# V copied by ScalarE in the prologue, idle matmuls at the start, earlier weight loads, other banks and halves

## The edit

The first x tile is loaded in two halves. The prologue's weight loads are issued after earlier x tiles. The copies of V of group 0 out of PSUM go to ScalarE. TensorE multiplies the identity with constants 12 times ahead of the first transposes and 24, 16 and 8 times after those of tiles 0, 1 and 2, into bank 5, and nobody reads the result. `h2_turn(0)` uses banks 4 and 5 in place of 0 and 1. The part of the output projection that fills gaps in the attention (`gen_o`) starts with four chunks of one bank, then four of the other. The last tile's last pass is done in two halves of 256 columns.

```diff
     def load_x(self, t):
...
+        n = 2 if t == 0 else 1
+        self.x_part[t] = [self.q.dma(
+            "Y", self.xin[t % 4][:, D // n * i:D // n * (i + 1)],
+            self.d["x"][t][:, D // n * i:D // n * (i + 1)], w)
+            for i in range(n)]
+        self.x_in[t] = self.x_part[t][-1]
...
     def x_stats(self, t):
...
+        part = self.x_part[t]
+        ta = self.stats(st, [(x[:, 512 * j:512 * j + 512],
+                              [part[j * len(part) // 4]])
                              for j in range(4)], mv)
...
     def gen_v(self, g, t0, n):
...
-        ev = self.q.do("V", lambda e: e.tensor_copy(dst, src),
-                       [t, free, self.ones_tok])
+        if g > 0:
+            ev = self.q.do("V", lambda e: e.tensor_copy(dst, src),
+                           [t, free, self.ones_tok])
+        else:
+            ev = self.q.do("S", lambda e: e.copy(dst, src),
+                           [t, self.ones_tok])
...
     def gen_o(self):
...
-        for kc in self.o_done:
-            for c in (2, 3):
...
+        c0 = self.ring[self.ring_at % 2] - 4
+        c1 = 5 - c0
+        order = [(kc, c0) for kc in range(4)] + [(kc, c1) for kc in range(4)]
+        order += [(kc, c) for kc in self.o_done[4:] for c in (c0, c1)]
+        for kc, c in order:
...
     def prologue(self):
...
-        for key, t in ((("v", 0, 0), 1), (("v", 0, 1), 2), (("k", 0), 3),
-                       (("q", 0), r.Q0 and 8 or 4), ("gate", r.Q0 and 9 or 5),
+        for key, t in ((("v", 0, 0), r.Q0 and 2), (("v", 0, 1), r.Q0 and 2),
+                       (("k", 0), r.Q0 and 3 or 1), (("q", 0), r.Q0 and 8 or 2),
+                       ("gate", r.Q0 and 9 or 5),
...
+        warm = {0: 24, 1: 16, 2: 8}
...
+        weights(0)
         self.x_stats(0)
         self.x_norm(0)
         self.scale(0)
         self.x_stats(1)
         self.x_norm(1)
+        for _ in range(12):
+            self.mm(self.bank(5, 256), k["idn"], k["cb"][:, 0:256], True, True,
+                    [self.k_tok])
         for t in range(r.NK):
             self.back(t)
...
+            for _ in range(warm.get(t, 0)):
+                self.mm(self.bank(5, 256), k["idn"], k["cb"][:, 0:256], True,
+                        True, [self.k_tok])
...
     def out_proj(self):
...
-                    self.h2_turn(0)
+                    self.h2_turn(0, 4)
...
-                self.h2_turn(t - 1)
+                self.h2_turn(t - 1, 4 * ((t - 1) % 2))
...
-    def h2_turn(self, t):
+    def h2_turn(self, t, sb):
...
-        sb = 4 * (t % 2)
...
     def last_pass(self, bank0):
...
+            cut = 512 if t < r.NQ - 1 else 256
+            tks = []
+            for h in range(512 // cut):
+                b = (bank0 + t + h) % 8
+                for i in range(ITN):
...
+                    tk = self.mm(self.bank(b)[:, 0:cut], self.hdn[:, t, i, :],
+                                 self.wd[m % WES][:, 512 * (i % 2) + cut * h:]
+                                 [:, 0:cut],
+                                 i == 0, i == ITN - 1, w, tok=(i == ITN - 1))
+                tks.append((b, tk))
...
```

More of the change, by code:

```diff
@@ L189, in __init__ @@
         self.x_in, self.x_mv, self.x_cast, self.x_sq = {}, {}, {}, {}
+        self.x_part = {}
         self.h1_v, self.h1_s, self.h1_tr = {}, {}, {}
@@ L396, in load_x @@
             w.append(self.x0_half)
-        self.x_in[t] = self.q.dma("Y", self.xin[t % 4][:, :],
-                                  self.d["x"][t], w)
+        n = 2 if t == 0 else 1
[4 more added lines that the diff above has]
+        self.x_in[t] = self.x_part[t][-1]
     def x_stats(self, t):
         x, st, mv = self.xin[t % 4], self.k["st"][t % 2], self.k["mv"][t % 4]
-        ta = self.stats(st, [(x[:, 512 * j:512 * j + 512], [self.x_in[t]])
+        part = self.x_part[t]
+        ta = self.stats(st, [(x[:, 512 * j:512 * j + 512],
+                              [part[j * len(part) // 4]])
                              for j in range(4)], mv)
@@ L744, in gen_o @@
     def gen_o(self):
-        for kc in self.o_done:
-            for c in (2, 3):
[L749 to L753, removed]
+        c0 = self.ring[self.ring_at % 2] - 4
[3 more added lines that the diff above has]
+        for kc, c in order:
+            self.mm(self.bank(4 + c)[:, :], self.gat[:, kc, 128:256],
+                    self.wo_at[kc][:, 512 * c:512 * c + 512],
+                    kc == 0, False, [self.ct("wo", kc), self.gat_tok[kc]]
+                    + (self.bf[4 + c] if kc == 0 else []))
+            yield 512
     def attention(self):
@@ L1057, in ffn @@
             if n == turn_at:
-                self.h2_turn(r.NQ - 1)
+                self.h2_turn(r.NQ - 1, 0)
             self.ffn_act(i, g, ready)
@@ L1157, in last_pass @@
         for t in range(r.NQ):
[L1158 to L1164, removed]
+            cut = 512 if t < r.NQ - 1 else 256
[3 more added lines that the diff above has]
+                for i in range(ITN):
+                    m = DC * WDS + i // 2
+                    w = [self.ct("wd", m)] + (self.bf[b] if i == 0 else [])
+                    tk = self.mm(self.bank(b)[:, 0:cut], self.hdn[:, t, i, :],
[3 more added lines that the diff above has]
+                tks.append((b, tk))
             if t < r.NQ - 1:
@@ L1171, in last_pass @@
             f, mv, st = self.f[t % 2], self.k["mv"][t % 4], self.k["std"]
[L1172 to L1179, removed]
+            for h, (b, tk) in enumerate(tks):
+                c = slice(cut * h, cut * h + cut)
+                ev = q.do("V", (lambda f=f, b=b, c=c, cut=cut: lambda e: e.tensor_tensor(
+                    f[:, c], self.bank(b, cut), self.k["ds2"][:, c],
+                    ALU.mult))(),
+                    [tk, self.ds_tok[DC], self.ds_tok[DC + 1],
+                     self.f_free.get(t - 2)])
+                self.bf[b] = [ev]
+                for j in range(h, h + cut // 256):
+                    tb = q.do("V", (lambda t=t, j=j, f=f: lambda e: e.bn_stats(
+                        st[:, t, DC + j, :], f[:, 256 * j:256 * j + 256]))(),
+                        [ev])
             ta = q.do("V", (lambda t=t, mv=mv: lambda e: e.bn_aggr(
```

## The computation

```python
x = x + layernorm(attn(layernorm(x)))     # attn: q, k, v, causal softmax, av * sigmoid(q @ gate_w.T + gate_b), @ o_w.T
x = x + layernorm(ffn(layernorm(x)))      # ffn: (silu(g * gate_s) * (u * up_s)) @ down_w.T * down_s
```

## The kernel as it stood

| what | value |
| --- | --- |
| time, median of 3 | 1715.67 us (1714.37 to 1716.13) |
| profiled execution, its own time | 1717.66 us |
| its span (core 6, the slowest) | 1715.9 us |
| spans of the role A cores (0, 2, 4, 6) | 1714.6, 1712.6, 1713.4, 1715.9 us |
| spans of the role B cores (1, 3, 5, 7) | 1710.0, 1711.7, 1712.7, 1711.5 us |
| TensorE matmul busy | 1661.5 us, 97% of the span |
| VectorE, ScalarE busy | 552.1 us (32%), 369.2 us (22%) |
| core 6, 20 to 45 us: share of the DMA engines' time | 1.00 to 1.05 |
| core 6, 50 to 60 us: VectorE, ScalarE busy | 6.21, 9.25 of 10 us |
| core 7, 50 to 60 us: VectorE, ScalarE busy | 9.15, 7.63 of 10 us |
| chain that ended last: its last DMA link, `a_yb<-y_d` | from 1690.10, 8.15 us |

### Its profile

One profiled execution on the slowest core, in us unless ns is written; L12 is line 12 of the kernel. 1 busy time (PEld: TensorE's weight loads), 2 busy tenths in 40 slices (PEclk: granted clock), 3 DMA queues, 4 the chain that ended last, 5 costly groups with the idle time before them and its releaser, 6 DMA issues.

```text
span 1715.9 us, 29179 instructions; the slowest of 8 cores (1710.0 to 1715.9 us)
## 1 busy us (share of the span) xinstructions
PE 1661.5 (97%) x11759; PEld 1108.6 (65%) x11820; DVE 552.1 (32%) x1222; ACT 369.2 (22%) x617; POOL 127.6 (7%) x245
## 2 busy tenths in 40 slices
PE   3999999999999899999999999999999999999996
PEld 3677677777765445666666666666666788888742
DVE  5555565555563565111111111111111011111254
ACT  3543434444343223111111111111111000000022
POOL 0000000000000000000000000000002111111000
PEclk9999999999999999999999999999999999999998
DMA  9634333433323336344334433443346454444476
GB/s 245 116 62 87 63 64 74 89 59 62 63 38 99 123 147 163 66 74 74 63 61 74 75 62 62 74 74 62 62 74 119 85 71 71 72 72 71 78 222 196
DMA packets 44348, 153.14 MB, mean 89 GB/s; under 512 B 5168, under 2 KB 6320, under 8 KB 39600
## 3 DMA queue, kind: packets, MB, share of 16 engines
q0 software_dynamic: 34704, 102.81, 35.5%
q1 hardware_dynamic: 9504, 48.38, 8.6%
HBM read 235.09 MB, written 18.87 MB: 148 GB/s over the span
## 4 chain that ended last, share of the span: by engine, by line
PE 93%; DMA 3%; DVE 2%; issue 1%; ACT 0%; DVEq 0%; ACTq 0%; SPq 0%; POOLq 0%
PE psum L358 92%; PE psum L363 1%; DMA xin<-x_l 1%; DMA a_wb<-wq_d 1%; DVE st L388 1%; DMA a_yb<-y_d 0%; DVE a_xb L944 0%; DVE a_Bb L550 0%; DVE a_V L513 0%; DVE a_yb L1205 0%; DVE psum L631 0%; ACT a_yb L1199 0%; ACT a_absq L533 0%; DVE a_yb L1210 0%; ACT a_h1b L418 0%
## 5 line engine op out<-in xcount | busy, mean ns | idle before, releaser
L358 PE MATMUL psum<-a_h2T,a_fw 128*128 128x384 bf16 x4128 | 671.3, 326 | 0.0
L358 PEld LDWEIGHTS psum<-a_h2T,a_fw 128*128 128x128 bf16 x4128 | 403.9, 98 | 266.8
L358 PE MATMUL psum<-a_wd,a_hdn 128*128 128x256 bf16 (+1 forms) x2764 | 344.6, 288 | 0.4
L358 PEld LDWEIGHTS psum<-a_wd,a_hdn 128*128 128x128 bf16 x2772 | 271.2, 98 | 73.5
L358 PE MATMUL psum<-a_h1T,a_wb 128*128 128x384 bf16 x1536 | 292.2, 326 | 2.5 <-DMA a_wb<-wq_d 0.6
L1035 DVE SCALAR_TENSOR_TENSOR a_hdn<-psum,cf,a_sg 128x384 bf16<-128x384 f32 x132 | 81.5, 618 | 594.4 <-PE psum L358 589.6
L1026 ACT ACTIVATE a_sg<-psum,cf 128x384 bf16<-128x384 f32 x132 | 76.5, 580 | 592.5 <-PE psum L358 592.5
L358 PEld LDWEIGHTS psum<-a_h1T,a_wb 128*128 128x128 bf16 x1536 | 145.4, 98 | 85.0 <-issue 0.9
L638 ACT ACTIVATE a_P<-psum 128x512 bf16<-128x512 f32 x192 | 109.5, 570 | 236.4 <-DVE psum L631 230.8
L358 PE MATMUL psum<-a_wb,a_h1T 128*128 128x256 bf16 x1152 | 148.9, 275 | 5.5 <-DMA a_wb<-wv_d 5.5
L631 DVE TENSOR_TENSOR psum<-psum,a_Bb 128x128 f32<-128x128 f32 (+3 forms) x225 | 108.0, 480 | 59.8 <-PE psum L358 59.7
(11 more groups left out here) (84 smaller groups left out, 852.3 us busy)
## 6 DMA issues: line engine op xcount, KB each, us to landing
a_fw<-wg_d POOLq DMA_DIRECT2D x43, 512.0 KB, 5.2
a_fw<-wu_d POOLq DMA_DIRECT2D x43, 512.0 KB, 6.0
a_wd<-wd_d POOLq DMA_DIRECT2D x66, 256.0 KB, 4.1
xin<-x_l SPq DMA_DIRECT2D x9, 1024.0 KB, 13.0
a_xb<-x_l SPq DMA_DIRECT2D x9, 1024.0 KB, 5.0
y_d<-a_xb SPq DMA_DIRECT2D x9, 1024.0 KB, 3.9
a_yb<-y_d SPq DMA_DIRECT2D x9, 1024.0 KB, 7.1
a_wb<-wv_d POOLq DMA_DIRECT2D x16, 512.0 KB, 7.9
```

The lines of the kernel that those rows point to most:

```text
L358: return self.q.do("T", lambda e: e.matmul(out, lhsT, rhs, start=start, stop=stop, skip_group_check=True), waits, tok)
```

## A guess before measuring

TensorE, busy for 97% of the span, was taken to bound the kernel. Role A's 5 us at the start and 4.5 us in the output projection sum to 9.5 of 1715.7 us; predicted 1706 us, range 1701 to 1711.

## On the chip

Change in run time: -0.3%.

| what | before | after |
| --- | --- | --- |
| time, median | 1715.61 us (8 runs) | 1709.74 us (8 runs) |
| ratio, with 95% interval | | 0.997 (0.9959 to 0.998) |
| profiled execution, its own time | 1717.66 us | 1709.89 us |
| its span, slowest core | 1715.9 us (core 6, role A) | 1708.3 us (core 3, role B) |
| spans of role A cores 0, 2, 4, 6 | 1714.6, 1712.6, 1713.4, 1715.9 us | 1703.8, 1703.0, 1705.8, 1705.0 us |

The kernel is faster by 5.9 us, 0.34%. Role A fell by 9.7 us in the mean of its four spans, role B by 4.3, both in the profiled execution; over seven executions after the change the means are 1704.6 us (A) and 1706.3 us (B). The slowest core is of role B in the profiled execution and in four others of these seven.

What follows compares the result with a forecast made beforehand.

Steps and rivals of the forecast that it cites:

- 5 us at the start: Role A's prologue: earlier V weights and idle matmuls speed the first projection, and backlog before the ninth tile's transposes shrinks; 5 us.
- 4.5 us in the output projection: Output projection, tile 0's transposes in banks 4 and 5: 3.5 us less wait, 1 us from slow matmuls; both roles.
- about 3 and 4.5 us for role B: Role B: some 3 us from its VectorE-bound prologue, 4.5 us from the output projection's wait.
- this mechanism: Output projection: the matmul after tile 0's transposes waits 4.54 us for VectorE's copy; banks 4 and 5 save 3.5 us.
- The slow matmuls behind the wait: Output projection: the first matmuls after the wait for VectorE's copy are slow; removing the wait gains 1 us more.
- The gain at the start: Prologue: earlier weights, idle matmuls and less backlog gain 5 us in role A; role B's VectorE-bound prologue gives some 3.
- the backlog behind it: Prologue, from the ninth x tile's arrival (48.36) to its transposes (60.02): TensorE backlog and VectorE's 4.4 us a tile can shrink.
- losing the V copy: Prologue: the V copy, 0.36 to 0.43 us, leaves VectorE for a ScalarE that is nearly as full.
- The halved last tile: Last tile's last pass in two halves: brings nothing, since VectorE is still held up by the last y load.
- The danger named: Prologue: idle matmuls and early weights delay x tiles 1 to 3, ScalarE becomes slowest; 9 tiles lose 1 us each, 1720 us.

## Looking back

### Why the prediction was right, and where it was not

The forecast was 1706 us (1701 to 1711), faster with a chance of 0.88; the kernel takes 1709.74 us, against 1715.61 before. It was a sum of 5 us at the start and 4.5 us in the output projection for role A (the even cores), and of about 3 and 4.5 us for role B (the odd cores).

**The main cause is the bank of the output projection's first transposes.** With only these moved from banks 0 and 1 to 4 and 5, the kernel before took 1709.8 us, 6.9 us less than the kernel before on the same chip; the whole change gave 5.9 us. With all of the change but this it took 1715.0 and 1717.9 us, against 1716.75. Before, the matmuls of the next 512 columns accumulate in bank 0 and must wait until VectorE has copied the transposes out of it. VectorE works in order, and its copy stands behind the statistics of tile 1:

```profile
561.32 2.35 DVE L944 SCALAR_TENSOR_TENSOR a_xb<-psum,mv,a_xb 128x2048 f32<-128x2048 f32 x1
...
563.77 2.47 DVE L388 BATCH_NORM_STATS2 st<-a_xb 128x6 f32<-128x512 f32 x4
...
567.50 0.68 DVE L983 COPY a_h2T<-psum 128x1024 bf16<-128x1024 bf16 x1
```

(Timeline of core 6 before.) The transposes were over at 563.8 us and the copy at 568.2. In banks 4 and 5 nothing needs that copy soon; the transposes wait only for the first of these three operations, which reads banks 4 to 7 (a wait of 0.93 us on core 6). The forecast named this mechanism and got its wait right: 3.5 us forecast, and 3.8 measured (the 4.7 us that filling the wait could not win back, less the new wait of 0.9).

**The slow matmuls behind the wait were mis-sized.** They were put at 1 us. When idle matmuls filled the wait and nothing else was changed, the time between the transposes of tile 0 and those of tile 1 came to 12.5 us on every core, in place of 14.2 to 15.3, so they cost 1.7 to 2.8 us. The granted clock was 0.50 (1.2 GHz) in the 4 us from 568 to 572 us on core 6, behind the idle wait, and 1.00 (2.4 GHz) there with the wait filled. The Trainium skill, page "TensorE: Matmul & The Clock Gate", section "What's actually happening", says that the array's clock is halved by default and that activity releases it; the two traces agree, with a granted clock of 0.50 and 8 matmuls in the 4 us behind the idle wait, and 1.00 and 20 matmuls behind the filled one. In all the banks gave 6.5 us to role A and 5.3 to role B, where 4.5 was forecast for both.

**The gain at the start failed, and is the step that made the forecast too low.** It was put at 5 us for role A and 3 for role B. Measured, role A's prologue ended 1.0 us sooner and role B's 2.5 us later. These are single executions; over three traces with the whole start of before (72.3 us for A, 105.8 for B) and three with the whole start of the change (72.0 and 107.3), A gains 0.4 us and B loses 1.6. In role A the first projection did start sooner (27.3 us against 32.1, mean of four cores), and ran in 1.9 to 2.4 us in place of 3.6. But from there to the end of the prologue it is 44.2 us against 40.4: the DMA engines were full before (a share of 1.00 to 1.05 from 20 to 45 us), so weights that come sooner push x tiles back. On core 6 the first V weights landed at 20.5 us in place of 25.4, and the fifth and sixth x tile at 31.8 and 37.6 in place of 26.3 and 32.7; the ninth came as before (47.6 against 47.8). Before, VectorE had the fifth tile early and then stood 6.44 us for the V copy behind the late projection, so that the sixth tile's statistics (second line) began at 37.42:

```profile
35.96 0.43 DVE L513 CAST a_V<-psum 128x256 bf16<-128x256 f32 x1 [6.44 <-PE psum L358]
...
37.42 2.46 DVE L388 BATCH_NORM_STATS2 st<-xin 128x6 f32<-128x512 f32 x4
```

After, it waits for x instead, and the sixth tile begins no sooner (the fifth and sixth tile's statistics):

```profile
31.85 2.47 DVE L389 BATCH_NORM_STATS2 st<-xin 128x6 f32<-128x512 f32 x4 [2.98 <-DMA xin<-x_l]
...
37.66 2.47 DVE L389 BATCH_NORM_STATS2 st<-xin 128x6 f32<-128x512 f32 x4 [1.40 <-DMA xin<-x_l]
```

The forecast had said that the ninth tile would hardly come sooner (48.36 and 48.12 us), and took 5 us from the backlog behind it all the same, which didn't shrink: 11.7 us from that tile to its transposes before, 11.5 after. On core 6, between 50 and 60 us, VectorE's busy time fell from 6.21 to 4.62 us and ScalarE's stayed full (9.25 and 9.36), and the ninth tile's transposes now wait 1.12 us for a V copy on ScalarE. With all of the new start except role A's earlier weight loads, role A's prologue took 73.9 us, 1.6 more than with the old start, so by these single traces most of what the earlier loads win (about 2 us) is spent by the rest: idle matmuls, halved first tile and V copy on ScalarE; which of them costs it was not separated. In role B, three of four cores got V's weights late and their first projection waited 4.6 to 5.7 us for them, so it ran its 3.57 us again in spite of the idle matmuls; on the fourth core the wait was 0.3 us and it took 1.91. Before, with no idle matmuls, it took 3.4 to 3.6 us on all four, three of which did not wait. What delays role B is not settled: issuing its own weights at the old tile changed nothing, putting role A's back made its prologue 0.8 us shorter and its spans no shorter, and role B's mean moved by 1.6 us between two traces of the same start. The idle matmuls alone were not tried.

**In the steady part of the prologue VectorE got nothing from losing the V copy.** The forecast counted its 0.36 to 0.43 us a tile as leaving VectorE. The copy had stood in a gap. Timeline of core 3 before, between the end of one tile's statistics and its reciprocal:

```profile
63.28 0.26 DVE L390 BATCH_NORM_AGGREGATE mv<-st 128x2 f32<-128x24 f32 x1
63.46 0.36 DVE L513 CAST b_V<-psum 128x256 bf16<-128x256 f32 x1
...
63.64 0.29 ACT L371 ACTIVATE mv<-mv,cf 128x1 f32<-128x1 f32 x1 [1.13 <-DVE mv L390]
...
64.03 0.16 DVE L375 RECIPROCAL mv<-mv 128x1 f32<-128x1 f32 x1 [0.21 <-ACT mv L371]
```

and after:

```profile
65.84 0.27 DVE L391 BATCH_NORM_AGGREGATE mv<-st 128x2 f32<-128x24 f32 x1
66.20 0.29 ACT L372 ACTIVATE mv<-mv,cf 128x1 f32<-128x1 f32 x1 [0.84 <-DVE mv L391]
...
66.60 0.16 DVE L376 RECIPROCAL mv<-mv 128x1 f32<-128x1 f32 x1 [0.49 <-ACT mv L372]
```

It is 0.75 us from aggregate to reciprocal before and 0.76 after: VectorE waits for ScalarE's square root there, and now does it idle. A tile takes 4.4 us in both. From the first projection to the end of the prologue role B took 74.2 us before and 74.3 after. This reading is from the two traces and not shown by a run: the copy alone was not put back.

**The halved last tile brought nothing, as forecast.** With it in one piece again, the end of the span behind the last matmul was 13.7 us in role A, against 13.8. The reason given, a VectorE held up by the last y load, holds: on core 6 after, ScalarE waited 3.05 us for that load, VectorE's last operation on the tile that it belongs to began at 1691.73, and the scaling of the first half followed at 1692.39, when the matmuls of both halves were over (1691.6).

**The sum.** Role A was forecast to fall by 9.5 us and fell by 9.7, a match by luck, for the terms are others: 6.1 from the banks (7.0 less the new 0.9 us wait), 1.0 at the start, 1.8 behind the last matmul, unforecast and with its cause open, and about 1 in the attention, where TensorE's wait of 0.9 us for ScalarE's Q copy (line 475), ahead of the first gap-filling matmul of the output projection, is gone in all five traced kernels with the new order of these matmuls and still there in those with the old. The order was not run alone. Waits of TensorE on core 6 before, 80 to 560 us (after, this line is missing):

```profile
PE psum L358 <- ACT a_qT L475: 0.9, 1, 0.9
```

Role B, forecast to fall by 7.5, fell by 4.3 (by about 5 over seven executions) and sets the time in five of them. The danger named, idle matmuls, late x tiles and a ScalarE that becomes the slowest, took back 3.8 of the 4.8 us that role A's first projection had won, not 9 us more. Its 48 idle matmuls at 0.21 us are 10 us; there are 60, with the 12 ahead of the first transposes, and on core 6 they took 11.1 us.

### What to carry to other kernels

When TensorE waits for a PSUM copy that is itself short, see what stands ahead of the copy on its engine: another bank for the transposes took away 4.7 us of waiting and 1.7 to 2.8 us of half clock behind it, for a new wait of 0.9 us, and did alone what the whole change does. Where the DMA engines were already full, an earlier load of weights moved the wait to the x tiles. Two traces of the same code differed by 1.6 us in role B's prologue, so a start needs more than one trace before and after. On a chip with two roles, read both: 3.3 us that only role A gained, with role B 1.7 us longer, did not show in the time. And a copy that sat in one of VectorE's waits gave nothing when it was moved away.

### What was unexpected of the hardware

- The idle wait of 4.5 us cost 4.7 us of stretch and then, by the comparison with the filled wait, 1.7 us on four cores, 2.2 and 2.5 us on two and 2.8 us on two: matmuls of 512 columns behind it ran at a granted clock of 0.50 for some microseconds.
- Role A's end, from the last matmul to the end of the span, was 15.2 to 15.6 us (means) in the three kernels built on the one before, and 13.0 to 13.8 in the five built on the changed one. Neither the halves nor the distance between the roles explains it; about 1 us of it stands between SyncE's last branch and the end of the span (2.2 to 2.4 us against 1.2 to 1.6).
- The first V projection of a role B core started anywhere from 29.5 to 34.9 us, in three kernels whose prologue is the same code.
